# New orders of stages: one pair's split and gathers a phase earlier, and five groups of unused matmuls taken out

**Profile.** How to read it: one execution, slowest core, us unless ns; L and a number is a source line. 1 busy time by engine, 2 the same in 40 slices (tenths; PEclk the granted TensorE clock), 3 DMA queues, 4 the chain that set the end, 5 groups by cost and what they waited for, 6 DMA issues and landing times.

```text
span 1271.3 us, 20256 instructions
## 1 busy us (share of the span) xinstructions
PE 1152.5 (91%) x8070; PEld 881.6 (69%) x8070; DVE 871.9 (69%) x1744; ACT 550.5 (43%) x926; POOL 123.1 (10%) x213
## 2 busy tenths in 40 slices
PE   6887999899999999999999999999999999998788
PEld 2655767677677767767776767767676776777477
DVE  2558485886959586785958587695958678595433
ACT  2034435263553536254453526355453626445332
POOL 1010101010100101010010101010010101001000
PEclk9899999999999999999999999999999999999899
DMA  9512030403012030302103030302203030300200
GB/s 376 223 49 50 24 76 5 88 16 83 24 52 55 12 84 13 84 24 77 31 27 80 1 92 16 84 24 56 51 18 86 5 86 22 77 8 26 59 9 9
DMA packets 49074, 72.51 MB, mean 57 GB/s; under 512 B 8258, under 2 KB 37586, under 8 KB 48082
## 3 DMA queue, kind: packets, MB, share of 16 engines
q1 hardware_dynamic: 48980, 71.21, 20.1%
HBM read 54.12 MB, written 16.79 MB: 56 GB/s over the span
## 4 chain that ended last, share of the span: by engine, by line
PE 48%; DVE 30%; issue 11%; POOL 3%; ACT 3%; SPq 2%; DMA 1%; DVEq 0%; POOLq 0%; ACTq 0%
PE VB L612 13%; PE SS L612 12%; PE FB L612 12%; PE LB L612 6%; DVE mx_ L1368 6%; POOL PR L598 3%; SPq L478 2%; DVE bias L1224 1%; DVE cond_ L1220 1%; DMA stack<-scr 1%; PE FB L780 1%; PE LB L638 1%; DVE x_ L1331 1%; DVE graph L1221 1%; DVE S L1288 1%
## 5 line engine op out<-in xcount | busy, mean ns | idle before, releaser
L1063 ACT ACTIVATE probs<-SS 128x1024 f32<-128x1024 f32 x128 | 124.0, 1026 | 121.9 <-PE SS L612 121.9
L612 PE MATMUL SS<-stack 98*128 98x256 bf16 (+1 forms) x1024 | 149.0, 274 | 29.4 <-ACT probs L1063 16.0
L1368 DVE TENSOR_REDUCE mx_<-SS 128x4 f32<-128x1024 f32 x128 | 149.9, 1211 | 2.8 <-PE SS L612 1.5
L612 PEld LDWEIGHTS SS<-stack 98*128 98x128 bf16 (+1 forms) x1024 | 90.4, 98 | 81.8 <-ACT probs L1063 31.8
L612 PE MATMUL SS<-xm_a,W 128*128 128x256 f32 x512 | 117.3, 382 | 0.1
L612 PE MATMUL VB<-big_a,W 128*128 128x256 f32 x512 | 115.8, 379 | 0.0
L612 PEld LDWEIGHTS SS<-xm_a,W 128*128 128x128 f32 x512 | 94.7, 190 | 17.2 <-issue 5.4
L598 POOL TENSOR_TENSOR PR<-PR,ri_f 128x640 f32<-128x640 f32 x32 | 40.7, 1271 | 668.5 <-DVE ri_f L1299 668.5
L612 PEld LDWEIGHTS VB<-big_a,W 128*128 128x128 f32 x512 | 96.2, 190 | 12.5
L1455 DVE SCALAR_TENSOR_TENSOR sil_l<-sil_l,xm_l 128x512 f32<-128x512 f32 x16 | 11.1, 692 | 87.7 <-ACT sil_l L1104 87.7
L612 PE MATMUL VB<-probs,vp 128*32 128x256 f32 x1024 | 68.5, 385 | 1.9 <-ACT probs L1063 0.2
(11 more groups left out here) (225 smaller groups left out, 2220.6 us busy)
## 6 DMA issues: line engine op xcount, KB each, us to landing
stack<-scr SPq DMA_DIRECT2D x256, 64.0 KB, 3.1
scr<-part SPq DMA_DIRECT2D x96, 128.0 KB, 1.9
stack<-scr SPq DMA_DIRECT2D x64, 128.0 KB, 3.1
graph<-in_adj SPq DMA_DIRECT2D x16, 440.0 KB, 3.3
W<-in_low SPq DMA_DIRECT2D x2, 2048.0 KB, 19.4
x<-in_x SPq DMA_DIRECT2D x16, 256.0 KB, 2.8
W<-in_w SPq DMA_DIRECT2D x1, 4096.0 KB, 16.7
out_x<-lout SPq DMA_DIRECT2D x16, 256.0 KB, 2.0
```

The source lines that it names most:

```text
L612: return pe.matmul(out_, lhsT, rhs, start=start, stop=stop)
L1063: act.activation(probs[:, u % 4, :, :].rearrange("p a t -> p (a t)"), SS[:, u % 2, :], ACT.Exp)\
L1368: dve.tensor_reduce(mx2[:, :, 2 * u:2 * u + 2].rearrange("p t k -> p k t"), SS[:, u % 2, :].rearrange("p (k t n) -> p k t n", k=2, t=TT), ...
```

**Timings so far.**

| what | us |
|---|---|
| device time, median of 3 runs (1271.71 to 1273.64) | 1272.2 |
| profiled execution's own time | 1273.01 |
| its span | 1271.3 |
| TensorE (PE) busy | 1152.5 (91%) |
| VectorE (DVE) busy | 871.9 (69%) |
| ScalarE (ACT) busy | 550.5 (43%) |
| matmuls without a use (VB<-ident, 320) busy | 48.3 |
| row maxima on VectorE (128), mean of one | 1.211 |
| exponentials of the scores on ScalarE (128), mean of one | 1.026 |
| gather of 64 KB (stack<-scr), from issue to landing | 3.1 |

**Reference program.**

```python
def reference(x, cond, mask, ...):
    x = L0(x, cond)   # low rank: two pairs of rank-8 products with gelu, weights made from cond; y + x
    x = L1(x, cond, mask)  # graph attention, 20 keys, two directions, labels of 11 kinds; v + relu(output)
    x = L2(x, cond)   # attention and MLP, below
    x = L3(x, cond)   # linear attention: softmax of q over features, of k over tokens; x + gate * h
    return x

def L2(x, c):                       # H = 256, NH = 16, DH = 16
    sh_msa, sc_msa, g_msa, sh_mlp, sc_mlp, g_mlp = split(silu(c) @ Wc + bc, 6)
    xm = modulate(ln(x), sh_msa, sc_msa)
    q, k, v = [(xm @ W + b).reshape(B, S, NH, DH) for W, b in ((Wq, bq), (Wk, bk), (Wv, bv))]
    w = softmax(einsum('bqhc,bkhc->bhqk', q / DH, k))
    x = x + g_msa * (einsum('bhqk,bkhc->bqhc', w, v).reshape(B, S, H) @ Wo + bo)
    xm2 = modulate(ln(x), sh_mlp, sc_mlp)
    return x + g_mlp * (gelu(xm2 @ W1 + b1) @ W2 + b2)
```

**Modification.** The split of k (rk, ck) and the last part of q (cq), the writes and the gathers of a sequence belong to part S, which is the sequence in part F: they run at the end of the phase in which its q and k are made, and no longer at the start of the next. Their progress counters become two of their own, and the first split and the gathers wait for the transfers of the sequence before. Stages d0 to d4 go. The orders of all five engines are new, BEGIN and END too (not shown); the matmuls without a use in the filling and draining phases (K) stay, at other places.

```diff
--- before.py
+++ after.py
 ORDER = {
     "PE": '''
-        F:low1 A:v F:low2 L:n2 A:d0 F:low3 F:low4 L:n2b A:d1 F:sum L:lq F:self A:m0 A:m1 F:gq0 A:m2 A:d2 A:m3 A:d3
-        F:gk A:m4 A:d4 A:x0 A:m5 A:m6 F:gq1 A:m7 L:lk A:x1 A:e0 F:gkt A:e1 A:e2 A:e3 F:s0 A:p0 A:e4 A:e5 A:p1 A:e6
-        L:lv A:e7 A:p2 A:p3 L:lkt A:ot F:s1 A:yt L:lqt A:wo F:t0 A:n1 L:lc F:t1 L:ly A:n1b F:pv A:h0 A:h1 F:n0 A:h2
-        A:h3 F:n0b L:n3b A:w2a0 F:q F:k L:lo A:w2a1 A:w2b0 A:w2b1
+        F:low1 A:v F:low2 L:n2 F:low3 F:low4 A:m0 A:m1 F:sum L:n2b A:m2 A:m3 F:self A:m4 A:x0
+        L:lq A:m5 A:m6 F:gq0 F:gk A:m7 L:lk A:x1 A:e0 A:e1 F:gq1 F:gkt A:e2 A:e3 A:p0 A:e4 F:s0 A:e5 A:p1 A:e6 L:lv
+        A:e7 A:p2 A:p3 L:lkt A:ot F:s1 L:lqt A:yt A:wo F:t0 L:lc A:n1 F:t1 L:ly A:n1b F:pv A:h0 A:h1 F:n0 A:h2 A:h3
+        F:n0b A:w2a0 F:q L:n3b F:k A:w2a1 A:w2b0 A:w2b1 L:lo
     '''.split(),
     "DVE": '''
-        A:cq A:rk F:low1 A:v A:ck L:n2 F:low3 L:n2b F:low4 F:sum L:lq F:self A:m0 A:m1 F:gq0 A:m2 A:m3 A:m4 A:x0 A:m5
-        A:m6 A:m7 F:gv F:gq1 A:x1 F:gk L:lk G:adj F:s0 L:lv L:ls F:r0 A:ot F:s1 A:wo F:r1 A:n1 L:lc A:n1b L:ly L:n3b
-        F:pv F:n0 F:n0b L:tanh L:lo F:q F:rq F:k A:w2b
+        F:low1 A:v L:n2 F:low3 L:n2b F:low4 A:m0 A:m1 A:m2 F:sum A:m3 F:self A:m4 A:x0 L:lq A:m5 A:m6 A:m7 F:gq0 A:x1
+        F:gv L:lk F:gq1 F:gk G:adj F:s0 L:lv L:ls F:r0 A:ot F:s1 A:wo F:r1 L:lc A:n1 A:n1b L:ly L:n3b F:pv F:n0 F:n0b
+        F:q F:rq F:k S:cq S:rk S:ck L:tanh A:w2b L:lo
     '''.split(),
     "ACT": '''
-        A:rk F:low2 T:exp L:n2 L:n2b L:lq F:gk A:e0 A:e1 A:e2 A:e3 L:lk A:e4 A:p1 A:e5 A:e6 A:e7 F:s0 A:p3 L:lkt A:yt
-        L:lqt F:s1 F:t0 A:n1 F:t1 A:n1b L:ly T:gelu A:h0 A:h1 T:exp F:n0 F:n0b T:gelu A:h2 L:n3b L:tanh A:h3 F:q F:rq
-        F:k
+        F:low2 T:exp L:n2 L:n2b F:gk A:e0 A:e1 L:lq A:e2 A:e3 L:lk A:e4 A:p1 A:e5 A:e6 A:e7 F:s0 A:p3 L:lkt A:yt L:lqt
+        F:s1 F:t0 A:n1 F:t1 A:n1b L:ly T:gelu A:h0 A:h1 T:exp F:n0 F:n0b T:gelu A:h2 A:h3 F:q L:n3b F:rq F:k L:tanh
+        S:rk
     '''.split(),
     "POOL": '''
-        L:parl F:low F:parq A:para A:xb1 G:r0 G:r1 F:parf L:xb3 A:xb2
+        F:low F:parq L:parl A:para A:xb1 G:r0 L:xb3 A:xb2 G:r1 F:parf
     '''.split(),
     "SP": '''
-        A:stack A:neg0 N:x A:neg1 N:adj L:store
+        N:x A:neg0 A:neg1 S:stack L:store N:adj
     '''.split(),
 }
 
...
@@ -383,8 +383,10 @@
         pe_att = progress("pe_att", "v m0 m1 m2 m3 m4 x0 m5 m6 m7 x1 "
                           + " ".join(f"e{u}" + (f" p{u // 2 - 1}" if u % 2 and u > 1 else "") for u in range(8))
                           + " p3 ot yt o")
-        act_att = progress("act_att", "c2k e0 e1 e2 e3 e4 o0 e5 e6 e7 o1 y")
-        dve_att = progress("dve_att", "cq rk vp ck m0 m1 m2 m3 m4 hi0 lo0 m5 m6 m7 hi1 lo1 ri yq x3")
+        act_split = progress("act_split", "c2k")
+        dve_split = progress("dve_split", "cq rk ck")
+        act_att = progress("act_att", "e0 e1 e2 e3 e4 o0 e5 e6 e7 o1 y")
+        dve_att = progress("dve_att", "vp m0 m1 m2 m3 m4 hi0 lo0 m5 m6 m7 hi1 lo1 ri yq x3")
         pe_mlp = progress("pe_mlp", "h0 h1 h2 h3 w2")
         act_mlp = progress("act_mlp", "h0 h1 h2 h3")
         dve_mlp = progress("dve_mlp", "x4")
@@ -410,7 +412,7 @@
 
 
             alone = first if a is None and lin is None else None
-            parts = {"A": a, "L": lin, "F": first, "G": first, "N": following, "M": alone, "T": a or lin or first,
+            parts = {"A": a, "L": lin, "F": first, "G": first, "S": first, "N": following, "M": alone, "T": a or lin or first,
                      "K": first if a is None and lin is None else lin if a is None and first is None else None}
             for part, name in (step.split(":") for step in order):
                 if parts[part] is not None:
@@ -467,9 +469,12 @@
                     .then_inc(ld_adj, 16)
 
             def fill_stack(it, s):
+                if not begun(it, s):
+                    for i in range(2):
+                        sp.wait_ge(*count(stacked[i], it, s, 16 * N_STACK, 1))
                 for j, (ready, out_sem) in enumerate(((act_qk.at(s, it, "c1k"), first_out),
-                                                      (act_att.at(s, it, "c2k"), first_out),
-                                                      (dve_att.at(s, it, "ck"), third_out))):
+                                                      (act_split.at(s, it, "c2k"), first_out),
+                                                      (dve_split.at(s, it, "ck"), third_out))):
                     sp.wait_ge(*ready)
                     for k in range(2):
...
@@ -825,12 +830,6 @@
                                   stack[0:KS, 0, h, t * P:(t + 1) * P], stack[0:KS, 1, h, :])
                 last.then_inc(*pe_att.inc(f"m{u}"))
 
-            def att_busy(it, s):
-
-                pe.wait_ge(*dve_att.at(s, it, "vp"))
-                for _ in range(4):
-                    mm(VB[:, 0:2 * P], bits[:, 0:P], bits)
-
             def att_turn_max(it, s, i):
                 pe.wait_ge(*dve_att.at(s, it, f"m{4 * i + 3}"))
                 for t in range(TT):
...
@@ -1010,7 +1009,7 @@
             def gat_turned(it, s, t):
                 act.wait_ge(*pe_gat.at(s, it, f"t{t}"))
                 if t == 0:
-                    act.wait_ge(*dve_att.prev(s, it, "ck"))
+                    act.wait_ge(*dve_split.prev(s, it, "ck"))
                 act.activation(PT[:, :, t * P:(t + 1) * P], FB[:, :, :].rearrange("p a (g n) -> p (a g) n", n=P), ACT.Copy)\
                     .then_inc(*act_gat.inc(f"t{t}"))
 
@@ -1029,6 +1028,7 @@
 
             def modulate_0(it, s):
                 act.wait_ge(*pool_f.at(s, it, "par"))
+                act.wait_ge(*pe_att.prev(s, it, "v"))
                 modulate(it, s, 0, nf, FB[:, 0, :], par_f[:, C:2 * C], par_f[:, 0:C])
 
             def modulate_1(it, s):
@@ -1040,6 +1040,9 @@
 
             def att_part_q(it, s):
                 act.wait_ge(*dve_qk.at(s, it, "q"))
+                if not begun(it, s):
+                    act.wait_ge(*count(first_out, it, s, 64, 1))
+                    act.wait_ge(*count(third_out, it, s, 32, 1))
                 act.activation(part[:, 0, 0], qk[:, 0], ACT.Copy).then_inc(*act_qk.inc("c1q"))
 
             def att_part_2q(it, s):
@@ -1051,8 +1054,8 @@
                 act.activation(part[:, 0, 1], qk[:, 1], ACT.Copy).then_inc(*act_qk.inc("c1k"))
 
             def att_part_2k(it, s):
-                act.wait_ge(*dve_att.at(s, it, "rk"))
-                act.activation(part[:, 1, 1], rest[:, 1], ACT.Copy).then_inc(*act_att.inc("c2k"))
+                act.wait_ge(*dve_split.at(s, it, "rk"))
+                act.activation(part[:, 1, 1], rest[:, 1], ACT.Copy).then_inc(*act_split.inc("c2k"))
 
             def att_exp(it, s, u):
                 act.wait_ge(*pe_att.at(s, it, f"e{u}"))
...
@@ -1347,15 +1350,15 @@
 
             def att_part_3q(it, s):
                 dve.wait_ge(*act_qk.at(s, it, "c2q"))
-                dve.tensor_tensor(part[:, 2, 0], rest[:, 0], part[:, 1, 0], ALU.subtract).then_inc(*dve_att.inc("cq"))
+                dve.tensor_tensor(part[:, 2, 0], rest[:, 0], part[:, 1, 0], ALU.subtract).then_inc(*dve_split.inc("cq"))
 
             def att_rest_k(it, s):
                 dve.wait_ge(*act_qk.at(s, it, "c1k"))
-                dve.tensor_tensor(rest[:, 1], qk[:, 1], part[:, 0, 1], ALU.subtract).then_inc(*dve_att.inc("rk"))
+                dve.tensor_tensor(rest[:, 1], qk[:, 1], part[:, 0, 1], ALU.subtract).then_inc(*dve_split.inc("rk"))
 
             def att_part_3k(it, s):
-                dve.wait_ge(*act_att.at(s, it, "c2k"))
-                dve.tensor_tensor(part[:, 2, 1], rest[:, 1], part[:, 1, 1], ALU.subtract).then_inc(*dve_att.inc("ck"))
+                dve.wait_ge(*act_split.at(s, it, "c2k"))
+                dve.tensor_tensor(part[:, 2, 1], rest[:, 1], part[:, 1, 1], ALU.subtract).then_inc(*dve_split.inc("ck"))
 
             def att_v(it, s):
                 dve.wait_ge(*pe_att.at(s, it, "v"))
```

More of the change, by code:

```diff
@@ L40 @@
     "PE": '''
[L41 to L45, removed]
+        F:low1 K:b_low2 A:v F:low2 F:low3 F:low4 F:sum F:self A:m0 A:m1 F:gq0 A:m2 A:m3 A:m4
+        A:x0 A:m5 F:gk A:m6 A:m7 F:gq1 A:x1 K:b_n2 A:e0 F:gkt A:e1 A:e2 A:e3 F:s0 A:p0 A:e4 M:mod M:modT A:e5 A:p1
+        K:b_low3 A:e6 A:e7 F:s1 K:b_low4 K:b_n2b K:b_self K:b_lq K:b_gq0 A:p2 A:p3 A:ot F:t0 K:b_lk K:b_gv K:b_s0 A:yt
+        A:wo K:b_lv K:b_lkt F:t1 A:n1 K:b_s1 F:pv K:b_lqt A:n1b K:b_t0 F:n0 K:b_lc K:b_t1 K:b_ly A:h0 A:h1 F:n0b
+        K:b_pv K:b_n3b A:h2 F:q F:k A:h3 K:b_n0 A:w2a0 A:w2a1 K:b_lo K:b_n0b A:w2b0 K:b_q A:w2b1
     '''.split(),
     "DVE": '''
-        A:cq A:rk F:low1 A:v A:ck F:low3 F:low4 F:sum F:self F:gq0 A:m0 A:m1 A:m2 A:m3 A:m4 A:x0 A:m5 A:m6 A:m7 F:gv
-        F:gq1 F:gk A:x1 G:adj F:s0 F:r0 F:s1 A:ot F:r1 A:wo A:n1 M:mod A:n1b F:pv F:n0 F:n0b F:q F:rq F:k A:w2b
+        F:low1 A:v F:low3 F:low4 G:adj F:sum F:self A:m0 A:m1 F:gq0 A:m2 A:m3 A:m4 A:x0 A:m5 A:m6 A:m7 F:gv F:gq1 A:x1
```

(32 more changed lines are left out.)

**Effect.** Run time went down by 4.7%.

The kernel after takes 1212.32 us (median of 4 runs, 1211.48 to 1213.56) against 1272.25 us before: a ratio of 0.9528, 95% interval 0.9512 to 0.9545, about 60 us less. The profiled execution has a span of 1209.8 us where before had 1271.3.

The account below looks back on a forecast made before the run. The prediction took TensorE to bound the kernel in a steady phase. Its terms, 38 + 12 + 4 - 10 = 44 us saved from about 1272 us, gave 1228 us, between 1204 and 1254 us, faster 0.89.

Parts of the forecast that it names:

- TensorE sets the time in a steady phase: Steady phase: TensorE, busy 1152.5 of 1271.3 us, sets its 72.53 us; other engines count only where TensorE waits for them.
- five groups of unused matmuls are 38 us: TensorE, 16 phases: removing five groups of four matmuls saves about 2.4 us each phase, provided useful work takes their places.
- a sum of 44 us: Whole kernel saving: 38 us unused matmuls, 12 us normalisation waits, 4 us exponential waits, less 10 us new maxima waits.
- the gathers end almost exactly when the scores need them: From key projection's end to first scores: splits, writes and gathers take some 14 us; TensorE has about 7.3 plus 6.5 us.
- The way to a slower kernel that was named: Gathers or VectorE's maxima 3.5 us late every phase: 56 us eats the gain, leaving 1284 us; slower given 0.08.
- The waits' terms: TensorE's waits: 12 of 14.5 us back for normalisation, about 4 of 16.0 for exponentials, 10 us new for eight maxima.
- The outer phases: Phases filling and draining the pipeline: given no term of their own, the matmul saving was counted over 16 phases alike.

**Why the prediction was right in direction and range, and wrong in what carries the gain.**

The main cause: from the first row maximum to the attention's residual the kernel goes at VectorE's pace, and the change lets VectorE's row maxima start 7.54 us into a steady phase, where they started at 14.07. Of these 6.53 us 3.14 go back, as other work of VectorE now stands among the maxima, and the rest of the phase gives 0.17; a phase is 3.56 us shorter. The earlier start takes two things together, gathers one phase ahead and an order that puts the scores in front of the sums and projections. One extra row maximum of 1.22 us lengthened a phase by 1.27 us; matmuls without a use, worth 2.4 us of TensorE, lengthened it by only 0.61 us.

What each part gives, by the length of a steady phase:

| kernel | us a phase | us of the whole kernel |
|---|---|---|
| before | 72.53 | 1272.3 |
| unused matmuls out, nothing else | 72.35 | 1278.9 |
| unused matmuls out, gathers ahead, old order | 75.07 | 1294.6 |
| the same, second half of the order new (GpSimd's and the DMA queue's whole) | 71.90 | 1254.1 |
| all of the change | 68.96 | 1212.3 |
| all, but gathers not ahead | 78.5 | 1357.4 |

The phase lengths are those of one traced run each, the times of the kernel are medians.

- That TensorE sets the time in a steady phase, and other engines count only where it waits for them, is the step that failed. It was read from the busy share, 91% over the span. A busy TensorE in strict order beside a VectorE that is 96 to 98% busy from the first maximum to the residual is no proof of which of the two is the limit; the doubled maximum shows that in this stretch it is VectorE, with TensorE close behind (0.61 of 2.4 us). For the 28.3 us from the residual to the end of the phase the sentence may hold: TensorE is busy 26.89 of them, VectorE 16.32, and no run tried that part.
- That five groups of unused matmuls are 38 us, if useful work takes their places, was the largest term of a sum of 44 us. (One group of 0.53 us times five would be 2.65 us a phase; the five read one by one hold TensorE for 2.38, so the 2.4 behind the 38 stands.) Taken out of the kernel before by themselves they gave back 0.18 us of 2.4 a phase, and the kernel became 0.5% slower (interval 0.26 to 0.72%), with a granted clock of 0.972 to 0.987 over its runs against 0.989 to 0.997. Put back into the kernel after, in its steady phases, they cost 8 us. The condition, that useful work takes their places, carries the gain, and the 38 us was the price of TensorE's hold, not of the critical path. That the total came within the range is partly luck: what the earlier maxima are worth happened to be near what was put down for the matmuls.
- That the gathers end almost exactly when the scores need them held: TensorE waits for them six times in all, 7.4 us in total (4.8 before). The way to a slower kernel that was named, gathers or maxima some 3.5 us late in every phase, did not happen. With the gathers put back to the phase's start and the rest of the change kept, TensorE waits 7.97 us for them in a phase and the kernel takes 1357.4 us.
- The waits' terms: for the normalisation 12 us were expected back and 13.9 came; for the exponentials 4 were expected and 12.3 came (the second query product and the key transpose now stand as cover between the scores of the second and third exponential; that this is the reason was not tried); for the maxima 10 us of new waits were expected and 3.1 came (7.6 before; 6.3 and 4.4 after). These three are about 17 us better than the sum had them, but they do not explain why 60 us came and not 44: other waits grew, those for the graph attention's probabilities and for the attention's output by 6 us each, and TensorE's idle time over the whole span fell by 8.1 us (118.8 to 110.7), near the 6 us that the three terms add up to. The rest of the 61.5 us between the spans is 53.4 us less busy time of TensorE. Such an account of one engine, busy and idle, adds up to the span whichever engine sets the pace, so its coming near is no sign that TensorE does.
- The outer phases, those that fill and drain the pipeline, were counted like the others. The two draining phases gave 8.1 us; the scores of the first of them start 6.2 us in, where they started 14.5 us in before. That the one comes from the other is read from the traces and not tried.
- Not named at all was that early splits can push back what VectorE does next. With the old second half they make TensorE wait 1.60 us a phase for the MLP's residual and lose 1.38 us to a slower clock; the new order avoids it by putting the linear attention's output projection and its residual last.

The Trainium skill, page "VectorE: DVE Perf Modes", section "Rules for kernel authors", calls the reduction the slowest of VectorE's operations and advises to think again where one stands on a hot path. The traces agree on the place: a row maximum over 1024 elements takes 1.217 us, eight of them 9.7 us of the 33.11 between first maximum and residual. They do not show it slower than other work of its size: over 640 float32 elements a reduction and an elementwise subtraction take 0.82 us each.

What stays open: how the 3.56 us a phase divide between less VectorE work up to the residual (1.85 us, the splits moved out) and less idle time (1.54 us) was read from the two traces and not tried apart; the early splits with the new second half, but without the new first half, gave only 72.35 - 71.90 = 0.45 us.

**What to carry to other kernels.**

When two engines run in strict order and both are nearly busy in a stretch, decide which is the limit by adding a known piece of work to each, one at a time: what it costs tells it. Work without a use that stands in waiting time isn't a saving when it goes; look at what the wait is for. A transfer brought forward pays only when its reader is moved up too, and when the work that feeds the transfer does not push back something on the path.

**What the runs showed of the hardware.**

In a filling phase the unused matmuls held the clock. With them out and nothing else changed, the filling phase from 81.81 to 153.77 us ran at a granted clock of 0.93, before at 1.00 in the like phase, and took 71.96 us against 68.72; over the runs the time followed the mean clock, 1272.0 us at 0.987 and 1285.6 us at 0.972. In a steady phase the clock was 1.00 with them and without.

Short waits in a row can be enough for the clock to fall. With the order of before and early gathers, waits of 1.60, 0.75 and 0.78 us were followed by four matmuls in 1.83 and eight in 2.92 us, at a granted clock of 0.61; without the first of the three waits the same groups took 1.13 and 1.99 us at a clock of 1.00. With the gathers put back to the phase's start and the rest of the change kept, after the one wait of 7.97 us, eight score matmuls took 1.89 us, not 1.05, and the granted clock from their start on was 0.50 for 3.39 us. The Trainium skill, page "TensorE: Matmul & The Clock Gate", section "Part 1: The HAM clock gate", says that TensorE runs at either 1.2 or 2.4 GHz, by how busy it has been. The trace agrees: a granted clock of 0.50 is the lower of these two levels, and the eight matmuls took 1.89 / 1.05 = 1.8 times as long.
